# Dense feed-forward parts of a decoder: output products in plain FP32, router and experts in one stage

### Which function is being tuned?

```python
# layer 0: 8 experts, top 2, hidden width 448
h = rms_weight * (x * rsqrt(mean(x * x) + EPS))
cw = one_hot(top_i) @ (top_w / top_w.sum())          # softmax of h @ gate_w, top 2
out = sum_e cw[:, e] * ((silu(h @ w1[e]) * (h @ w3[e])) @ w2[e])
return hidden_states + out
# layer 2: 8 experts, top 2, hidden width 512, and one shared expert
for e in range(E):
    h = gelu(xf @ w1[e] + b1[e])
    out = out + combine[:, e:e + 1] * (h @ w2[e] + b2[e])
shared = gelu(xf @ ws1 + bs1) @ ws2 + bs2
# layer 3: 16 experts in 4 groups, the best 2 groups, top 4 of those, and a shared expert of width 256
tw = sigmoid(logits)[top 4 of (sigmoid(logits) + bias) in the two best groups]; tw = tw / tw.sum() * 2.5
y = (silu(x @ gate_w[e]) * (x @ up_w[e])) @ down_w[e]
sh = silu(x @ sh_gate_w) * (x @ sh_up_w) @ sh_down_w
```

### What does the change do?

- `Parts` and `Store` are gone, and `Experts` holds the router. Its order starts with the weights of two units, the logits, and then "fill": gate and up products of some units as plain FP32 products of the unsplit input and weights. These are the shared units (with their output products) in layers 2 and 3, and the first two units of layer 0 and the first one of layer 3 (`ahead`). The rows are transposed ahead of the fill's product number `rows_at` (8, 10, 12), and through one PSUM bank instead of two.
- In a gated fill the up bank is copied by ScalarE to F and multiplied on GpSimd; in place of banks 6 and 7 there is bank 6 alone, since bank 7 is the router's.
- In the main part gate and up products stay three FP32R products. The output product is one FP32 product on the unsplit hidden tile; the ScalarE copy and VectorE subtraction of each hidden tile are gone. Of the weights only gate and up are split.
- The first units, left from the fill, are multiplied by their row on GpSimd ("weigh") at the start of the main part, beside that part's own tiles.
- A row is loaded once for neighbouring units that use the same one: 12 loads in place of 28 in layer 0, 8 in place of 32 in layer 2, 16 as before in layer 3 (a load for two experts is two DMAs).
- Layer 3 finds its top four by 16 MAX8 and 16 MATCH_REPLACE in place of the comparison over 4096 columns. Layer 2's gate bias is one product of 128 columns in place of 16, its b2 products come ahead of the main part, and its shift comes ahead of the ranking. Layer 0's sum of x and its normed input goes from VectorE to GpSimd.

```diff
--- before.py
+++ after.py
...
 class Routing3(Routing):
...
-        self.rank_dve(e, self.sel, s, 16, 4, self.t1, self.t2)
         st = self.st
...
+        for i in range(16):
+            self.step(e, e.max8(st[:, 32 + 8 * i:40 + 8 * i], s[:, 16 * i:16 * i + 16]))
+        self.step(e, e.memset(view(st[:, 36:], [8, 16], [1, 4]), BIG))
+        for i in range(16):
+            self.step(e, e.match_replace(self.t1[:, 16 * i:16 * i + 16], st[:, 32 + 8 * i:40 + 8 * i], s[:, 16 * i:16 * i + 16], BIG))
+        self.step(e, e.tt(self.sel, self.t1, s, ALU.not_equal))
...
+    def __init__(self, k, l, A, route, x, hidden, units, shared, ahead, rows_at, fn, gated, bias=None):
...
-        self.H, self.A = A.parting(3, 768), A.parting(4, 1024)
-        self.G = Slots([k.ps[i] for i in ([4, 5] if gated else [4, 5, 6, 7])])
-        self.U = Slots([k.ps[6], k.ps[7]])
...
+        self.S, self.F = A.ring(4 if gated else 6, 512), A.ring(hidden, 512) if gated else None
+        self.H = A.parting(3, 256 * (self.w - 1))
+        self.G = Slots([k.ps[i] for i in ([4, 5] if gated else [4, 5, 6])])
+        self.U0, self.U = Slots([k.ps[6]]), Slots([k.ps[6], k.ps[7]])
...
+        fill = [(u, c) for u in list(shared) + list(range(ahead)) for c in range(NC)]
+        main = [(u, c) for u in range(ahead, len(units)) if u not in shared for c in range(NC)]
...
+        self.order = [("part", u, 0) for u in n[:2]] + [("logits", 0, 0)]
...
+        pend = []
+        for i, uc in enumerate(fill):
+            if i == rows_at:
+                self.order.append(("rows", 0, 0))
+            self.order.append(("fill", *uc))
+            if uc[0] in self.shared:
+                pend.append(uc)
                 if len(pend) > 2:
                     self.order.append(("down", *pend.pop(0)))
-        self.order += [("parts", *x) for x in late] + [("down", *x) for x in pend + late]
...
+        self.order += [("down", *uc) for uc in pend]
+        if rows_at >= len(fill):
+            self.order.append(("rows", 0, 0))
+        first, pend = [uc for uc in fill if uc[0] not in self.shared], []
+        self.first = list(first)
+        for i, (u, c) in enumerate(main):
+            if c == 1 and n.index(u) + 2 < len(n):
+                self.order.append(("part", n[n.index(u) + 2], 0))
...
+            if first:
+                self.order.append(("weigh", *first[0]))
+                pend.append(first.pop(0))
+            self.order.append(("up", u, c))
+            pend.append((u, c))
+            m = 2
+            while len(pend) > 2 and m:
+                self.order.append(("down", *pend.pop(0)))
+                m -= 1
+        self.order += [("down", *uc) for uc in pend]
...
+    def three(self, e, o, u, i, c):
+        h, n = self.H[u], 128 * (self.w - 1)
+        wh, wl = R(h[:, i * 128:i * 128 + 128]), R(h[:, n + i * 128:n + i * 128 + 128])
+        hi, lo = R(self.xh[:, ch(c)]), R(self.xl[:, ch(c)])
+        e.matmul(o, wh, hi, start=True, stop=False)
+        e.matmul(o, wh, lo, start=False, stop=False)
+        return e.matmul(o, wl, hi, start=False, stop=True)
...
+    def logits_pe(self, e):
+        k, r = self.k, self.route
+        bank, E = r.Mb[1], r.E
+        if r.bias is not None:
+            e.matmul(bank[:, 0:16 * E], k.cst("ones")[0:1, :], view(r.bias, [0, 16], [1, E]), stop=False)
+        for i in range(16):
+            ins = e.matmul(bank[:, i * E:i * E + E], self.x[:, tile(i)], k.wt(self.l, "gate"), start=r.bias is None,
+                           stop=r.bias is None or i == 15)
+        ins.then_inc(*k.summed.up((r.tag, "logits", 0)))
...
+    def rows_pe(self, e):
+        k, r = self.k, self.route
+        E = r.E
+        e.wait_ge(*k.made_v[r.tag, "weights"])
+        for c in range(NC):
+            e.wait_ge(*k.made_v[r.tag, "rows", c - 1])
+            for i in range(4):
+                ins = e.transpose(r.Mb[1][0:E, tile(i)], r.w[:, (4 * c + i) * E:(4 * c + i) * E + E], k.cst("id"))
+            ins.then_inc(*k.summed.up((r.tag, "rows", c)))
...
+    def fill_pe(self, e, u, c):
+        k, t = self.k, self.tag
+        uc = (u, c)
+        e.wait_ge(*k.ffn[self.l]["in"])
+        e.wait_ge(*k.made_a[t, "hidden", self.G.before[uc]])
+        e.matmul(self.G[uc][:, :], self.weights(u, 0), self.x[:, ch(c)]).then_inc(*k.summed.up((t, "gate", u, c)))
+        if self.gated:
+            e.wait_ge(*k.made_a[t, "copied", self.U0.before[uc]])
+            e.matmul(self.U0[uc][:, :], self.weights(u, 1), self.x[:, ch(c)]).then_inc(*k.summed.up((t, "up", u, c)))
+    def up_pe(self, e, u, c):
+        k, t = self.k, self.tag
+        uc = (u, c)
+        e.wait_ge(*k.made_v[t, "part", u])
+        e.wait_ge(*k.made_a[t, "hidden", self.G.before[uc]])
+        self.three(e, self.G[uc][:, :], u, 0, c).then_inc(*k.summed.up((t, "gate", u, c)))
+        if self.gated:
+            if self.U.before[uc] is not None:
+                e.wait_ge(*k.made_v[t, "product", self.U.before[uc]])
+            else:
+                e.wait_ge(*k.made_a[t, "copied", self.last])
+                e.wait_ge(*k.made_v[self.route.tag, "rows", NC - 1])
+            self.three(e, self.U[uc][:, :], u, 1, c).then_inc(*k.summed.up((t, "up", u, c)))
+    def down_pe(self, e, u, c):
+        k, t = self.k, self.tag
+        uc = (u, c)
+        if not self.gated:
+            e.wait_ge(*(k.made_a[t, "hidden", uc] if u in self.shared else k.made_g[t, "weighed", uc]))
+        elif u in self.shared:
+            e.wait_ge(*k.made_g[t, "product", uc])
+        elif uc in self.filled:
+            e.wait_ge(*k.made_g[t, "weighed", uc])
+        else:
+            e.wait_ge(*k.made_v[t, "product", uc])
+        first, last = u == self.downs[0][0], u == self.downs[-1][0]
+        e.matmul(k.ps[c][:, :], self.weights(u, self.w - 1), (self.F if self.gated else self.S)[uc], start=first, stop=last
+                 ).then_inc(*k.summed.up((t, "down", u, c)))
 
     def pe(self, e):
...
+        k = self.k
         for what, u, c in self.order:
...
+            if what == "logits":
+                self.logits_pe(e)
+            elif what == "rows":
+                self.rows_pe(e)
+            elif what == "fill":
+                self.fill_pe(e, u, c)
+            elif what == "up":
+                if self.l == 2 and (u, c) == self.main[0]:
+                    for i in range(NC):
+                        e.wait_ge(*k.made_v["route2", "rows", i])
+                        e.matmul(k.ps[i][:, :], k.wt(2, "b2"), self.wT[0:8, ch(i)], start=False, stop=False)
+                self.up_pe(e, u, c)
+            elif what == "down":
+                self.down_pe(e, u, c)
...
     def pool(self, e):
         k, t = self.k, self.tag
+        for uc in self.filled if self.gated else ():
+            e.wait_ge(*k.made_a[t, "copied", uc])
+            e.tt(self.F[uc], self.F[uc], self.S[uc], ALU.mult).then_inc(*k.made_g.up((t, "product", uc)))
+        if self.l == 0:
+            for c in range(NC):
+                x = k.xT[:, ch(c)]
+                e.tt(x, x, k.lnT[:, ch(c)], ALU.add).then_inc(*k.made_g.up((t, "sum", c)))
         for what, u, c in self.order:
...
+            if what in ("weigh", "up"):
+                g = self.group[u]
+                s = (self.F if what == "weigh" else self.S)[u, c]
+                e.wait_ge(*(k.made_g[t, "product", (u, c)] if what == "weigh" else k.made_a[t, "hidden", (u, c)]))
+                e.wait_ge(*self.spread[g % 2][g])
+                e.tt(s, s, self.W[g][:, ch(c)], ALU.mult).then_inc(*k.made_g.up((t, "weighed", (u, c))))
 
     def sp(self, e):
         k, t = self.k, self.tag
+        self.route.store_sp(e, self.scr, self.stored, self.route.E)
         e.wait_ge(*self.stored["rows"])
...
 def ffn_stages(k, l):
...
     before = [Norm(k, f"norm_ffn{l}")]
     if l == 1:
         return before + [Sparse(k)]
...
+    A = Area(k, parts=2 * T + 3 * (256 if l == 2 else 512))
     if l == 0:
...
+        hT = A.get(T)
+        r = Routing0(k, A, hT)
+        before.append(RootMean(k, "root_mean", hT, r.W.items[1], A.get(16)))
         units = []
         for p in range(4):
...
+            units += [[2 * p]] * 3 + [[2 * p, 2 * p + 1]] + [[2 * p + 1]] * 3
+        return before + [Experts(k, 0, A, r, hT, 10, units, [], 2, 8, ACT.Silu, True)]
+    if l == 2:
+        units = [[u // 4] for u in range(32)] + [None] * 4
+        return before + [Experts(k, 2, A, Routing2(k, A, k.lnT), k.lnT, 0, units, range(32, 36), 0, 10, ACT.Gelu, False, "b1")]
+    units = [[e] for e in range(16)] + [None] * 2
+    return before + [Experts(k, 3, A, Routing3(k, A, k.lnT), k.lnT, 7, units, range(16, 18), 1, 12, ACT.Silu, True)]
```

More of the change, by code:

```diff
@@ L3030, in step, with logits_dve, rows_dve @@
         e.wait_ge(*k.made_v[key])
[L3032 to L3054, removed]
+    def logits_dve(self, e):
         k, t, E = self.k, self.tag, self.E
         self.steps = 0
[L3057 to L3062, removed]
+        e.wait_ge(*k.summed[t, "logits", 0])
```

(47 more changed lines are left out.)

221 lines of the change are left out of this document (63 added, 158 removed).

### Where does the old version spend its time?

How to read it: one execution, slowest core, us unless ns; L and a number is a source line. 1 busy time by engine, 2 the same in 40 slices (tenths; PEclk the granted TensorE clock), 3 DMA queues, 4 the chain that set the end, 5 groups by cost and what they waited for, 6 DMA issues and landing times. The chain is left out here.

```text
span 3250.3 us, 41029 instructions
## 1 busy us (share of the span) xinstructions
PE 2742.1 (84%) x15806; PEld 1632.0 (50%) x15806; DVE 2101.0 (65%) x3333; ACT 1359.3 (42%) x2690; POOL 1151.5 (35%) x1077
## 2 busy tenths in 40 slices
PE   6989998699979998577788887688878998997499
PEld 3544554577734443345555565555643333334377
DVE  4444435499968841367578875499756766766698
ACT  1233332266526640122255553377733333333165
POOL 2323211066511100066444541277513444451054
PEclk8889998799979988789799998699989999998699
DMA  2000001033300020145212222134200000001032
GB/s 89 1 1 1 1 1 68 9 132 120 104 38 1 1 83 0 40 108 162 65 54 55 79 69 101 53 143 143 78 1 0 1 1 1 1 1 44 2 136 85
DMA packets 38373, 168.29 MB, mean 52 GB/s; under 512 B 9889, under 2 KB 12706, under 8 KB 26498
## 3 DMA queue, kind: packets, MB, share of 16 engines
q1 hardware_dynamic: 36642, 162.53, 14.9%
q0 software_dynamic: 1536, 3.15, 0.4%
HBM read 147.77 MB, written 16.78 MB: 51 GB/s over the span
## 5 line engine op out<-in xcount | busy, mean ns | idle before, releaser
L306 PE MATMUL ps<-parts 128*128 128x512 f32 (+8 forms) x6552 | 1347.6, 416 | 155.9 <-DVE parts L320 63.9
L306 PEld LDWEIGHTS ps<-parts 128*128 128x128 f32 (+3 forms) x6552 | 853.3, 191 | 670.4 <-issue 224.3
L316 ACT ACTIVATE work<-ps 128x512 f32<-128x512 f32 (+5 forms) x878 | 475.0, 569 | 622.4 <-PE ps L306 513.3
L320 POOL TENSOR_TENSOR work<-work 128x512 f32<-128x512 f32 (+1 forms) x384 | 495.1, 1290 | 653.7 <-DMA work<-scr_w 256.2
L336 DVE TENSOR_REDUCE fw_sb<-ps 128x2 f32<-128x1024 f32 (+3 forms) x384 | 415.4, 1087 | 274.6 <-PE ps L306 274.2
L320 DVE TENSOR_TENSOR parts<-work,parts 128x512 fp32r<-128x512 f32 x332 | 451.0, 1373 | 35.0 <-ACT parts L316 34.2
L306 PE MATMUL ps<-work 128*32 128x256 f32 (+5 forms) x2396 | 368.4, 427 | 35.9 <-DMA work<-work 27.8
L316 ACT ACTIVATE fw_sb<-ps 128x512 f32<-128x512 f32 (+5 forms) x394 | 204.6, 536 | 310.7 <-PE ps L306 270.1
L316 ACT ACTIVATE parts<-work 128x512 fp32r<-128x512 f32 x332 | 208.7, 630 | 110.9 <-DVE work L320 95.9
L310 PE MATMUL ps<-wc_sb,fw_sb 128*128 128x128 f32 x1128 | 209.8, 300 | 36.7 <-DVE work L357 11.7
L306 PEld LDWEIGHTS ps<-work 128*32 128x32 f32 (+2 forms) x2396 | 138.4, 138 | 199.3 <-issue 136.1
(11 more groups left out here) (142 smaller groups left out, 3200.7 us busy)
## 6 DMA issues: line engine op xcount, KB each, us to landing
work<-scr_w SPq DMA_DIRECT2D x72, 1024.0 KB, 4.7
work<-scr_places SPq DMA_DIRECT2D x64, 256.0 KB
work<-scr_sk SPq DMA_DIRECT2D x64, 128.0 KB, 2.7
scr_sp<-wr_sb SPq DMA_DIRECT2D x64, 128.0 KB, 2.2
fw_sb<-in_f SPq DMA_DIRECT2D x1, 6528.0 KB, 18.4
fw_sb<-in_f SPq DMA_DIRECT2D x1, 5376.0 KB, 15.5
fw_sb<-in_f SPq DMA_DIRECT2D x1, 4608.0 KB, 17.9
work<-scr_w SPq DMA_DIRECT2D x8, 512.0 KB, 5.6
```

The source lines that it names most:

```text
L306: return self.e.matmul(o, l, r, start=start, stop=stop) if self.e else Unwritten()
L316: return self.e.activation(o, i, f, bias=bias, scale=scale)
L320: return self.e.tensor_tensor(o, a, b, op) if self.e else Unwritten()
```

### How long did it take before?

| | us |
|---|---|
| median of three runs | 3249.65 |
| lowest, highest run | 3240.26, 3250.17 |
| profiled execution, its own time | 3252.1 |
| its span in the trace | 3250.3 |
| TensorE, VectorE, ScalarE, GpSimd busy in the span | 2742.1, 2101.0, 1359.3, 1151.5 |

### What did the forecast say?

TensorE was taken to bound the loops of layers 0 and 3, VectorE's split that of layer 2, with TensorE nearly idle in router stretches. From 3252.1, +1.7 - 60.3 - 19.0 = -77.6 and -2.45 gave 3172 us, range 3140 to 3212.

### What happened to the run time?

Run time went down by 2.6%.

The changed kernel takes 3161.65 us (median of four runs, 3160.24 to 3162.99), before 3249.91 in the runs beside it: ratio 0.9737, 95% interval 0.972 to 0.9755. The forecast was 3172 in a range of 3140 to 3212.

What follows compares the result with a forecast made beforehand.

Steps and rivals of the forecast that it cites:

- Layer 2, -60.3 forecast: Layer 2's stage falls from 308.2 to 247.9 us; 40 of it from pairs at 1.55 against 1.86.
- Layer 0, +1.7: Layer 0's stage rises from 277.1 to 278.8 us, with gated pairs at 2.24 against 2.13.
- Layer 3, -19.0: Layer 3's stage falls from 210.2 to 191.2 us, its router chain covered by fill products.
- the logits and first products: Start of layer 3's stage: logits 5.6 us, then three FP32 products before ScalarE is free at about 10.1.
- VectorE's chain: Router steps in layer 3, forecast to end at 27.5 us, or 32.5 with GpSimd's interference, covered by fill until 35.0.
- The rest, 0 forecast: Code outside the three feed-forward parts: the sum gave it no change.
- B: Rival: each change between FP32R and FP32 costs 0.12 us in the main loops, +70, time 3242; chance 0.05.
- C: Rival: an FP32R product costs 0.215 us once nothing holds TensorE up, -21, time 3151; chance 0.10.
- D: Rival: layer 2 stays at 1.86 us a pair, bound by the chain to the output product, +40, 3212; chance 0.06.
- E: Rival: GpSimd's multiplications become the bound in layer 2's loop and first steps of layers 0 and 3, 3275; chance 0.04.
- A: Rival: the router chain outlasts its cover, layer 3 +19.8 us and layer 0 +4.8, time 3197; chance 0.15.
- One reading ahead of the sums: Loops of layers 0 and 3: TensorE taken as full, at 2.13 us per pair of unit and chunk.

Runs made afterwards that it cites:

- e0: The changed kernel run again with no edit: median 3156.9 us, ratio 0.9714 to the kernel before.
- e1: The changed kernel with three FP32R output products of a split hidden tile in layers 0, 2 and 3: 3182.4 us (one run).
- e2: The changed kernel with three FP32R output products in layers 0 and 3 only, one FP32 product in layer 2: 3141.7 us, ratio 0.9679.
- e3: The changed kernel with layer 3's ranking over 4096 columns and layer 2's row load for every unit put back: 3159.9 us (one run).
- e5: e1 with the main part's multiplication by the row on VectorE in place of GpSimd, all three layers: 3097.5 us, ratio 0.9532.
- e7: The kernel before with only the multiplication by the row moved from GpSimd to VectorE in all three expert loops: 3164.4 us, ratio 0.9735.
- e6: e2 with rows transposed earlier in layers 0 and 3, and layer 2's multiplication by the row on VectorE: 3142.6 us, ratio 0.9666.

### Why was the prediction right?

- **Layer 2, -60.3 forecast, -61.4 measured (-64.3 in e0).** A pair of unit and chunk costs 1.55 us as summed, the wait for VectorE is gone, and the shared units and the row's load lie under the router. e1 shows that the output product alone is worth 38.3 of it; 40 was forecast.
- **Layer 0, +1.7 against +3.0 (-1.4 in e0).** The output product's loss, 2.26 against 2.13 a pair, is paid back by the fill. e1 and e2 put that loss at 8 to 13 us.
- **Layer 3, -19.0 against -20.5 (-19.3 in e0).** The fill ended at 33.2 (35.0 forecast). The term that was mis-sized is the logits and first products: the logits took 3.75 us, not 5.6 (in e0 they took 5.62, and the stage 190.6 of the 191.2 forecast). VectorE's chain ended at 27.0 (27.5 forecast), but that is three errors that cancel: the logits ended 1.9 early, the ranking by MAX8 and MATCH_REPLACE took 8.4 us and not 9.9, and the other steps took some 2.9 longer than before, which the sum had at nothing. One of them, over 256 columns with two inputs in SBUF, took 1.45 us beside GpSimd and 0.42 before.
- **The rest, 0 forecast, -13 measured** in the trace (-6.2 in e0). The prediction treated 2451 us of unedited code as fixed. This is the term that it left out, and in the trace it is more than the 10 us between forecast and result. It is luck in part that the three stages came so near in this execution, -78.9 against -77.6: in e0 the same program gave -85.0. The same unedited code took 2423.9 to 2450.9 us in the twelve profiles above, and 2437.9 and 2444.7 in two executions of one program. One stretch in layer 1, of the kernel before and after:

```profile
1155.20:1199.90 44.70, 40.84 (x258) 16.75 (x254) 12.84 (x20) 21.67 (x41) 2.45 (x4) 0.77 0.00 1
```
```profile
1152.50:1192.40 39.90, 35.53 (x262) 15.04 (x254) 12.95 (x20) 21.86 (x41) 2.46 (x4) 0.96 0.00 1
```

The same work took 4.8 us less at a mean granted clock of 0.96 than at 0.77. The whole stretch between the feed-forward parts of layers 2 and 3 shows the same in all twelve profiles: it runs from 671.1 us at a mean granted clock of 0.934 (e3) to 682.1 at 0.920 (the changed kernel), and the others lie between in nearly the order of their clocks; the two unedited stretches ahead of it do so more loosely. So the rest goes with the granted clock; what sets that was not tried.

The rivals: B (a change of type costs time) falls, as 1.55 between output products leaves nothing for it. C (an FP32R product costs 0.215) falls: the fastest loop, e5's layer 2, has 619 products in 140 us, 0.226 each. D (layer 2 stays at 1.86) falls by the 1.55, and e1 brings the 1.87 back with the split. E (GpSimd becomes the bound) did not occur, as GpSimd took 1.28 of 1.55 us; twice its work was not tried. A (the router's chain outlasts its cover) did not decide in the changed kernel but is real: e3.

One reading ahead of the sums was wrong: TensorE was not full in the loops of layers 0 and 3, though its idle time there is 0.0. e7 left TensorE's work as it was, and in its layer 0 (665 to 865) 882 FP32R products came in 200 us, 2.04 a pair and not 2.13; the stages fell from 277.1 to 265.7 and from 209.9 to 203.5. So the split beside GpSimd held TensorE there too, by some 4%.

What the prediction saw but did not follow is the cause behind the cause. It named GpSimd's multiplications as what the split's two inputs in SBUF meet, at 1403 ns, and then priced the removal of the split. e7 shows that moving these multiplications away was worth as much as the change. With them gone the FP32 output product is a loss in layer 2 as well: 243.8 us with it (e6), 223.5 with three FP32R products (e5). In layers 0 and 3 it was one even beside GpSimd (e2). The Trainium skill, "SBUF — State Buffer", section "Who interferes with whom", says that a VectorE instruction with two SBUF inputs and a GpSimd one that reads SBUF shut each other out, while one with a single SBUF input, outside VectorE's two-port modes, does not contend. The runs agree: 1393 ns with GpSimd and 685 without for the split, and 674 to 687 with GpSimd and 687 without for the product with one input in PSUM. All the rest of the change, without the FP32 output product, is worth the difference of e7 and e5: 9.3, 19.9 and 25.2 us. That is the merged stages, the fill, the loads and the router's edits together; undoing the ranking alone had cost layer 3 13 to 15 us (e3).

### What carries over to other kernels?

Where an operation takes twice the time of one of the same shape elsewhere in the trace, ask first which engine it collides with, and try moving that engine's work, before the operation itself is designed away. Idle time of 0.0 on an engine does not show that it is full. An FP32 product at 0.86 us in place of three at 0.23 was worth it here only while the split that it saves was the bound. Idle router time of one stage can take in independent products, but the last thing that the next stage waits for, here the row's load, has to start as soon as its input is ready.

### What did the runs show beyond that?

- 32 loads of 1 MB in place of 8 (157 in place of 32 GB/s in layer 2's main part) did not move the stage: 207.4 us in both.
- The logits, the same 32 records in each layer, took 3.74 us at a granted clock of 1.00 in some executions of the changed kernel and its variants, and 5.6 to 6.2 us at 0.58 to 0.64 in others.
- MAX8 over 16 columns took 3.37 us for 16 of them, against 4.17 over 64: a quarter of the columns, four fifths of the time.
